# Two-layer transformer on one core: one expert-number load per routed tile on TensorE instead of two

## The edit

TensorE's two loads per tile, one ahead of the up products (L996) and one ahead of the down products (L1010), are replaced by one. It stands between the up products of tile j+2 and the down products of tile j and loads the number of tile j+3. Four registers are used in turn, so that a tile's number stays until its down products, three steps later.

```diff
             def tile_up(j, b):
                 if has(j, NT):
-
-                    e = pe.value_load(tile_expert[0:1, j:j + 1], min_val=0, max_val=E - 1)
+                    e = expert[j % 4]
                     if j < E:
                         pe.wait_ge(w_lo, 2 * NS + 2 * j + 1)
...
             def tile_down(j, b):
                 if has(j, NT):
-                    e = pe.value_load(tile_expert[0:1, j:j + 1], min_val=0, max_val=E - 1)
+                    e = expert[j % 4]
...
+            expert = [None] * 4
+
+            def load_expert(j):
+                if has(j, NT):
+                    expert[j % 4] = pe.value_load(tile_expert[0:1, j:j + 1], min_val=0, max_val=E - 1)
+
             def tile_step(j, b):
                 tile_turn(j + 3, 1 - b)
                 hidden_turn(j, b)
                 tile_up(j + 2, b)
+                load_expert(j + 3)
                 tile_down(j, b)
```

## What the kernel has to compute

```python
scores = jax.nn.softmax((xt @ gate_w.T).astype(jnp.float32), axis=-1)
_, idx = jax.lax.top_k(scores + gate_bias, TOPK)
weights = jnp.take_along_axis(scores, idx, axis=1).astype(x.dtype)
...
for e in range(N_EXPERTS):
    gate_e = jnp.sum(jnp.where(idx == e, weights, 0.0), axis=1)
    h = jax.nn.silu(xt @ w1[e].T) * (xt @ w3[e].T)
    y = y + gate_e[:, None] * (h @ w2[e].T)
```

## Baseline

| | before |
|---|---|
| time, median of 3 runs | 1286.0 us (1284.66 to 1286.0) |
| the profiled execution | 1285.41 us, span 1283.4 us, mean granted clock 0.97 |
| PE busy, whole span | 1170.1 us (91%) |
| PE busy, 680 to 740 us | 59.61 of 60 us, granted clock 1.00 |
| DVE, ACT busy, 680 to 740 us | 35.91 us, 29.33 us |
| routed tiles | first up product at 614.6 us, last down products at 815 us |

### Its profile

How to read it: one execution, slowest core, us unless ns; L and a number is a source line. 1 busy time by engine, 2 the same in 40 slices (tenths; PEclk the granted TensorE clock), 3 DMA queues, 4 the chain that set the end, 5 groups by cost and what they waited for, 6 DMA issues and landing times.

```text
span 1283.4 us, 27171 instructions
## 1 busy us (share of the span) xinstructions
PE 1170.1 (91%) x10082; PEld 909.4 (71%) x10098; DVE 874.9 (68%) x1603; ACT 693.0 (54%) x1322; POOL 452.0 (35%) x587
## 2 busy tenths in 40 slices
PE   7999968999999979999899999579999999978887
PEld 4566546777777458888688888468888888745565
DVE  1441216899998484555456555469999999769997
ACT  2122317889887323234544444247777777666664
POOL 0100012233321117744400000356565564256674
PEclk9899988999999999999899999779999999999999
DMA  7333134445661014210233333211111100000011
GB/s 258 115 115 111 74 117 151 166 136 171 201 215 30 2 50 148 103 63 1 71 100 99 99 97 99 72 30 32 34 29 32 35 26 19 2 5 30 30 34 38
DMA packets 64334, 103.93 MB, mean 81 GB/s; under 512 B 9104, under 2 KB 47680, under 8 KB 63696
## 3 DMA queue, kind: packets, MB, share of 16 engines
q1 hardware_dynamic: 50800, 58.14, 13.7%
q0 software_dynamic: 13408, 44.05, 10.7%
HBM read 60.22 MB, written 41.94 MB: 80 GB/s over the span
## 4 chain that ended last, share of the span: by engine, by line
PE 70%; POOL 8%; issue 7%; ACT 6%; DVE 5%; DMA 2%; SPq 2%; POOLq 0%; ACTq 0%; DVEq 0%
PE banks L825 7%; PE banks L833 5%; PE banks L783 5%; PE banks L854 4%; PE banks L867 4%; PE banks L657 4%; PE banks L648 3%; PE banks L1003 3%; POOL fpq L604 3%; PE banks L1005 3%; PE banks L1004 3%; PE banks L842 2%; PE banks L680 2%; PE banks L934 2%; PE banks L933 2%
## 5 line engine op out<-in xcount | busy, mean ns | idle before, releaser
L1510 DVE TENSOR_REDUCE rmax<-banks 128x16 f32<-128x2048 f32 x64 | 146.6, 2291 | 58.3 <-PE banks L783 57.6
L825 PE MATMUL banks<-ident,prob 128*128 128x128 f32 x1024 | 139.0, 279 | 15.4 <-ACT prob L1153 11.8
L1153 ACT COPY prob<-banks 128x512 f32<-128x512 f32 x256 | 137.8, 592 | 18.9 <-PE banks L825 18.3
L1517 DVE TENSOR_TENSOR prob<-banks,rmax 128x2048 f32<-128x2048 f32 x64 | 146.4, 2287 | 1.1
L513 POOL DMA_INDIRECT yrow<-placed_y,place x64 | 63.3, 989 | 208.4 <-DMA placed_y<-ey 192.5
L1180 ACT ACTIVATE prob<-prob 128x2048 f32<-128x2048 f32 x64 | 122.7, 1917 | 19.0 <-DVE prob L1517 18.9
L825 PEld LDWEIGHTS banks<-ident,prob 128*128 128x128 f32 x1024 | 111.8, 141 | 29.4 <-ACT prob L1153 18.9
L560 POOL DMA_INDIRECT placed_x<-mxn,place x64 | 63.9, 998 | 46.2 <-DVE tile_expert L1692 27.0
L466 POOL DMA_INDIRECT record<-qkv_table,idx x32 | 30.5, 953 | 139.6 <-PE banks L854 126.1
L498 POOL TENSOR_SCALAR k_pair<-kv,minus_z,half_s 128x256 f32<-128x256 f32 x64 | 38.4, 606 | 112.2 <-DVE kv L1536 112.2
L783 PE MATMUL banks<-k_pair,qT 32*128 32x256 f32 x1024 | 73.1, 404 | 0.0
(11 more groups left out here) (232 smaller groups left out, 3026.9 us busy)
## 6 DMA issues: line engine op xcount, KB each, us to landing
placed_x<-zeros SPq DMA_DIRECT2D x8, 1152.0 KB
ex<-placed_x SPq DMA_DIRECT2D x72, 128.0 KB, 2.1
placed_y<-ey SPq DMA_DIRECT2D x72, 128.0 KB, 1.7
qkv_table<-trec SPq DMA_DIRECT2D x16, 512.0 KB, 2.6
w_sb<-in_w SPq DMA_DIRECT2D x10, 512.0 KB, 5.2
wst<-in_w_gu POOLq DMA_DIRECT2D x4, 1024.0 KB, 6.0
out<-resid SPq DMA_DIRECT2D x32, 128.0 KB, 1.7
w_sb<-in_w SPq DMA_DIRECT2D x10, 256.0 KB, 4.4
```

The source lines that it names most:

```text
L825: mm = pe.transpose(PS[:, 4 + r % 2, c * P:(c + 1) * P], prob[:, b, 4 * r + c, :], ident[:])
L1153: nc.scalar.copy(prob[:, b, 4 * r:4 * r + 4, :].rearrange("p a n -> p (a n)"), PS[:, 4 + r % 2, :]).then_inc(a["pT"], 1)
L1510: dve.tensor_reduce(rmax[:], sc, AX.X, ALU.max).then_inc(a["rmax"], 1)
L1517: dve.tensor_tensor(prob[:, b], sc, spread(rmax[:], P), ALU.subtract).then_inc(a["shifted"], 1)
```

## Expected

The routed-tile stretch was taken as bound by how densely TensorE is fed. An excess of 10.3 us less 0.4 for the first tile gave 1286.0 - 9.9 = 1276.1; allowing for late rows, 1276.5 us, range 1273.5 to 1281.5.

## On the chip

Faster: a run takes 0.81% less time than it did.

The changed kernel takes 1275.32 us (median of 6 runs, 1269.69 to 1275.95), the kernel before 1284.8 us in the same comparison. The ratio is 0.9919, 95% interval 0.9903 to 0.9935: 10.4 us faster (8.3 to 12.5). The forecast was 1276.5 us.

What follows compares the result with a forecast made beforehand.

Steps and rivals of the forecast that it cites:

- The step that named the load ahead of the up products (L996) as the cause: Routed tiles: this register load explains L1003's 21.3% of the chain against 16.2%, an excess of 10.3 us.
- The step that called the load ahead of the down products free: Routed tiles, L1010: this load hides behind six long up products, costs nothing, and its replacement is equally free.
- The step that let the gain reach the end nearly whole: After the routed tiles: 9.9 us should reach the end whole, less a little for rows that may arrive late.
- The step that left the first tile out of the gain: Start of the routed tiles: the very first tile waits for something else, about 0.4 us, leaving 9.9 of 10.3 us.
- The rival: Denser products bring half TensorE clock for some 24 us more, losing 12 us, about 1288 us; slower by over 0.2%: 0.04.

## Review

### Why the prediction was right, and where it was not

The kernels side by side. A step is the spacing of two tiles' first up products; the 68 steps are those behind the start of the stage, in one profiled execution of each kernel:

| where the loads stand | ratio to before | 68 steps | median step |
|---|---|---|---|
| before: one ahead of the up, one ahead of the down products | 1 | 183.8 us | 2.72 us |
| one a tile, ahead of the up products it serves | 0.9974 | 180.3 us | 2.57 us |
| one a tile, a step early, still ahead of up products | 0.9971 | 181.1 us | 2.57 us |
| two a tile, both behind up products | 0.9931 | 175.2 us | 2.55 us |
| the change: one, behind up products | 0.9919 | 177.0 us | 2.54 us |
| the change, with the result's store a step later | 0.9899 | 172.4 us | 2.53 us |
| two a tile, both ahead of the up products | 1.0132 | 199.5 us | 2.93 us |

**Main cause.** The gain comes from taking the register load away from its place between the short products and the up products. With that load alone moved behind the up products, and still two loads a tile, the kernel gained 8.9 us of the change's 10.4; with the change's one load moved back ahead of the up products, and nothing else undone, it gained only 3.7 us.

The timelines show why the place matters. A load there starts when seven products are still to start before the one behind it, in 48 of 64 steps read. Seven short ones (down products at 0.12 us, turns at 0.11) are about 0.8 us of lead. From the start of a load to the weights of the product behind it, in steps where TensorE waited for them, 0.74 to 0.84 us passed when the load was quick, at 0.30 us (the rest is register instructions and gaps between them), and 0.98 to 0.99 us when it took 0.50 or more. So a quick load is nearly covered, and behind a slow one the array runs dry. In the changed kernel nine products are still to start in most steps, 1.7 us ahead of the first down product, since the six up products among them take 0.23 us each; any load fits. The Trainium skill (Perfetto Trace Analysis, Sequencer Loop) says that the sequencer pushes an engine's instructions into a queue, where they wait, and executes control instructions itself. The traces agree: in the steady steps the first weights behind a load ahead of the up products never started less than 0.15 us after the load's last register instruction had ended, while the products ahead of it went on.

**The step that named the load ahead of the up products (L996) as the cause** of the first up line's excess in the chain (5.1% of 202 us, 10.3 us) held. After the change the three up lines hold 14.0, 13.9 and 14.0% of the chain, and the median step fell from 2.72 to 2.54 us.

**The step that called the load ahead of the down products free** missed. Dropping that one alone gained 3.3 us (1.7 to 4.9). Hardly anything waited behind it, but without it the load ahead of the up products was quicker: 306 ns in the median instead of 423, and 500 ns or more in 10 of 68 steps instead of 19. It is not the count that makes loads slow: with two loads in a row ahead of the up products the median was 303 ns, and the second of a pair never took more than 316. Idle time right behind an instruction is not all that it can cost.

**The step that let the gain reach the end nearly whole** missed in size. With the change and the result's store issued a step later the 68 steps took 172.4 us, 11.4 us less than the 183.8 before; with the change alone they took 177.0, so 4.6 us of it were given back (one trace each). At 2.54 us a step the rows of seven tiles came too late, after transfers of 3.4 to 3.9 us, issued behind the store of a result that SyncE had to wait for. The prediction took off 0.4 us for it.

**The step that left the first tile out of the gain**, as waiting for something else for 0.4 us, missed too. The first up product waited for its load as well, and from the first turning product to it the stage took 1.65 us instead of 2.51.

That the total still came out as forecast has a further reason that the prediction did not name: the first steps became 1.3 us shorter. The granted clock was half for 3.41 us there instead of 6.83, and the second tile's up products mostly followed at 0.23 us instead of 0.43; part of that was lost again in a longer wait for the fourth tile's turn. This goes with the place of the load in every trace: the first steps took 8.95 to 9.12 us, with 3.41 us at half clock, in the four kernels that load the up products' number a step early, and 10.0 to 10.6 us, with 6.83 us at half clock, in the four others. No run shows by what way the load's place changes the clock. Another 1.6 us of the 10.6 between the two profiled spans lie outside the stage, and nothing ties them to the change. So the forecast of 1276.5 us rested on a right cause and, for its closeness, on errors that happened to balance: 4.6 us given back that it put at 0.4, and 2.2 us gained at the start of the stage, most of which it did not count.

**The rival**, a longer stretch at half the clock, did not come. The granted clock was 1.00 from 616.73 to 795 us in the changed kernel, and the half-clock stretch at the start of the stage became shorter, not longer.

**Left open:** why a load takes 300 ns in one step and 540 in another. Slow ones were seen mostly ahead of the up products; behind them, where two were made per tile, 71 of the 72 loads for the up products stayed within 295 to 313 ns. No run isolates it, nor why the load ahead of the down products makes the other one slower.

### What to carry to other kernels

A load into a register cost here what the queued array work ahead of it did not cover: put it behind the longest products, even if it must then be made a step early. When a step becomes shorter, look at once at the transfers with only two buffers, and at the in-order queue that issues them: a store that waits for its result ahead of the next load took back 4.6 of 11.4 us here by the traces, and in the slower kernel the same order cost nothing measurable.

### What the runs showed of the hardware

- When a load started, TensorE's sequencer was 3 to 10 products ahead of the array in the steady steps of the kernels with one load in a place: mostly 7 ahead of the up products, and mostly 9 behind them in the changed kernel. In time that was about 0.8 us behind short products and 1.7 us behind long ones.
- The load of one 4-byte number from SBUF into a TensorE register took 293 to 567 ns. Its two register instructions take 0.17 us, and with the gaps 0.29 us from the load's end to theirs. A second load in the same place cost 0.28 us a step ahead of the up products, and about 2.8 us in 72 steps behind them.
- Products behind a load waited for it even where they used another number, loaded a step before: with the load so placed ahead of the up products the kernel gained 3.7 us, not 10.4.
- Half the TensorE clock (1.2 of 2.4 GHz) was granted at the start of the stage, in the kernel before at 613.68 us, after TensorE had started only four short products since 608.71 us. It lasted 6.83 us in four kernels and 3.41 us in the four others, and full clock came back while TensorE was busy.
- Transfers of the same 128 KB took 1.9 to 3.9 us from issue to landing in the changed kernel, and 1.9 to 2.9 us when they were issued 1.5 us earlier in the step. In the kernel before, the same shift took the longest from 3.7 to 3.3 us.
